# A graph layer with mixture of experts: destination terms spread by wide products and 32x32 transposes, and a reordered start of the experts

## The edit

Three parts. In the loop, ScalarE copies a group's 8 destination terms eight times side by side (`ad_wide`, 64 columns), TensorE uses this as the weights of two products that move 256 columns of `one_hotT` each, and VectorE turns the result with four 32x32-block transposes into [edge, term] in SBUF (`ad_edge`). The one-hot of the sums then reads its lane numbers in SBUF, and is made before the first logit step. In the router the tile numbers are copied to PSUM, and the expert of a tile is found by partition and turned by TensorE. The last two of the second-layer weights are loaded behind the first tiles' first-layer weights, and TensorE waits for them at its first use.

```diff
+COPIES = P // 2 // (2 * HEADS)
+QUAD = 32
+LEFT = 2
...
+                    def widen_terms(s):
+
+                        act.sem_inc(waited, 1)
+                        act.load([win_reg], win[0:1, bass.ds(s, 1)])
+                        k = act.snap(win_reg, min_val=0, max_val=NW - 1)
+                        act.activation(ad_wide[:, s % HOTS, :, :], adc[:, bass.ds(k, 1), :].broadcast_to((P, COPIES, 2 * HEADS)),
+                                       ACT.Copy).then_inc(ad_wide_ready, 1)
...
                     def spread(n, s, r):
 
-                        pe.load([win_reg], win[0:1, bass.ds(s, 1)])
-                        k = pe.snap(win_reg, min_val=0, max_val=NW - 1)
+                        pe.wait_ge(ad_wide_ready, n + 1)
                         pe.wait_ge(hotT_ready, n + 1 + AHEAD)
-                        for j in range(G):
-                            mm = pe.matmul(ad_bank[r % ADS][:, j * 2 * HEADS:(j + 1) * 2 * HEADS], one_hotT[:, r % HOTS, j, :],
-                                           flat(adc[:, bass.ds(k, 1), :]), start=True, stop=True)
+                        edges = one_hotT[:, r % HOTS, :, :].rearrange("p b (q e) -> p q b e", e=QUAD)
+                        for half in range(2):
+                            low = half * HALF
+                            mm = pe.matmul(ad_bank[r % ADS][low:low + HALF, 0:2 * P], flat(ad_wide[:, r % HOTS, :, :]),
+                                           edges[:, 2 * half:2 * half + 2, :, :], start=True, stop=True)
                         return mm
...
-                    def hot(s, r, place):
-
-                        dve.tensor_tensor(one_hot[:, r, :, :], lanes(place).unsqueeze(1).broadcast_to((P, G, P)),
+                    def hot(s, r):
+
+                        dve.tensor_tensor(one_hot[:, r, :, :], iota_row[:, :].unsqueeze(1).broadcast_to((P, G, P)),
...
-                        ad = ad_bank[r % ADS][:, 0:G * 2 * HEADS].rearrange("p (j a) -> p j a", j=G)
+                        ad = ad_edge[:, r % 2, :].rearrange("p (j c) -> p j c", c=QUAD)
                         some = z[:, r % 2, :, :]
-                        if part_no == 0:
+                        if part_no == -1:
+                            dve.wait_ge(ad_ready, n + 1)
+                            for q in range(P // QUAD):
+                                own = slice(q * QUAD, (q + 1) * QUAD)
+                                dve.transpose(ad_edge[own, r % 2, :],
+                                              ad_bank[r % ADS][own, q % 2 * P:(q % 2 + 1) * P]).then_inc(ad_turned, 1)
+                        elif part_no == 0:
                             dve.wait_ge(gather_done[r], ring_count(n, r))
-                            dve.wait_ge(ad_ready, n + 1)
+                            dve.wait_ge(ad_turned, n * 4 + 4)
...
                         weigh(n, r)
-                        if ahead >= 2:
-                            logits(n + 2, (r + 2) % RING, 0)
+                        logits(n + 2, (r + 2) % RING, -1)
                         if ahead >= 5:
-                            hot(s + 5, (r + 5) % RING, r + 2)
+                            hot(s + 5, (r + 5) % RING)
+                        logits(n + 2, (r + 2) % RING, 0)
...
-                    for e in range(NX - 2):
-                        second_layer(e)
-                    sp.wait_ge(zeros_ready, 1)
-                    sp.dma_start(out[N:N + SPARE, :], zeros[:, :]).then_inc(zeros_in, 16)
+                    for e in range(NX - 2 - LEFT):
+                        second_layer(sp, e)
                     sp.wait_ge(experts_ready, 1)
...
+                    act.activation(bank[4][:, 0:UT], tile_no[:, :], ACT.Copy).then_inc(numbers_ready, 1)
...
-                        dve.tensor_tensor(in_tile[m % PLACES], tile_no[:, :].unsqueeze(1).broadcast_to(grid),
+                        dve.tensor_tensor(in_tile[m % PLACES], bank[4][:, 0:UT].unsqueeze(1).broadcast_to(grid),
...
-                    v3.done(dve.tensor_tensor(past_e[:, :, :], tile_no[:, :].unsqueeze(2).broadcast_to(grid),
-                                              tiles_upto[:, :].unsqueeze(1).broadcast_to(grid), ALU.is_ge))
...
+                    v3.done(dve.tensor_scalar(past_e[:, :], tiles_upto[:, :], minus_lane[:, 0:1], 0.0, ALU.add, ALU.is_le))
...
+                    for e in range(NX - 2 - LEFT, NX - 2):
+                        second_layer(sp, e)
                     tiles(sp, step)
...
-                    pe.wait_ge(w2_in, 16 * NX)
...
+                            if f == 0 and isinstance(u, int) and u == 0:
+                                pe.wait_ge(w2_in, 16 * NX)
```

More of the change, by code:

```diff
@@ L122, in turning_steps @@
             s += 1
-        gates[s + 1] = k
+        s += 1
+        while s in mixes:
+            s += 1
+        gates[s] = k
     return turns, gates
@@ L205, in graph_layer @@
             z = sb(scope, "z", [P, 2, G, HEADS])
+            ad_wide = sb(scope, "ad_wide", [P, HOTS, COPIES, 2 * HEADS])
             late = flat(w2_sb[:, (NX - 2) * KF:NX * KF, :])
@@ L234, in graph_layer @@
             b_o = part(D)
+            ad_edge = b_o.rearrange("p (a c) -> p a c", a=2)
             xn = part(XN * D).rearrange("p (s d) -> p s d", s=XN)
@@ L334, in graph_layer @@
             g1 = Chain(sem("g1"))
-            lanes_ready = sem("lanes_ready")
             ad_bank, sum_bank = bank[0:4], bank[4:8]
             ADS, SUMS = len(ad_bank), len(sum_bank)
-            def lanes(r):
-                return ad_bank[r % ADS][:, 128:128 + P]
             def spare_of(r):
@@ L346, in gates_at @@
             def gates_at(r):
-                return ad_bank[r % ADS][:, 32:32 + G * NX].rearrange("p (t e) -> p t e", e=NX)
+                return ad_bank[r % ADS][:, 256:256 + G * NX].rearrange("p (t e) -> p t e", e=NX)
             def mixed_tile(s):
@@ L354, in alpha @@
             def alpha(r):
-                return ad_bank[r % ADS][:, 64:64 + G * HEADS].rearrange("p (j h) -> p j h", j=G)
+                return ad_bank[r % ADS][:, 0:G * HEADS].rearrange("p (j h) -> p j h", j=G)
             self_alpha = bank[7][:, 384:384 + NT * HEADS].rearrange("p (t h) -> p t h", t=NT)
@@ L393, in graph_layer @@
             ad_ready = sem("ad_ready")
+            ad_wide_ready = sem("ad_wide_ready")
+            ad_turned = sem("ad_turned")
             logit_step = sem("logit_step")
@@ L660, in off @@
                         act.activation(key_offs, keys[:, q % KEYS, s % KBLK, :], ACT.Abs, bias=minus_lane[:, :]).then_inc(key_off, 1)
+                    win_reg = act.alloc_register("act_win")
+                    def widen_terms(s):
[4 more added lines that the diff above has]
+                                       ACT.Copy).then_inc(ad_wide_ready, 1)
                     def hotT(n, r):
@@ L700, in step @@
                             act.wait_ge(ad_ready, n + FAR_ON - HOTS + 1)
+                            widen_terms(s + FAR_ON)
                             hotT(n + FAR_ON, r + FAR_ON)
@@ L709, in _ @@
                     with act.Fori(0, passes) as c:
+                        act.wait_ge(windows_ready, c * 2 + 2)
+                        act.sem_inc(waited, 1)
+                        act.wait_ge(pool_ready, 3)
                         for r in range(FAR_ON):
@@ L713, in _ @@
                                 act.wait_ge(ad_ready, c * NGRP + r - HOTS + 1)
+                            widen_terms(r)
                             hotT(c * NGRP + r, r)
@@ L822, in _ @@
                     passes = pe.value_load(passes_i[0:1, 0:1], min_val=1, max_val=MAXPASS)
-                    win_reg = pe.alloc_register("pe_win")
                     def spread(n, s, r):
-                        pe.load([win_reg], win[0:1, bass.ds(s, 1)])
-                        k = pe.snap(win_reg, min_val=0, max_val=NW - 1)
+                        pe.wait_ge(ad_wide_ready, n + 1)
                         pe.wait_ge(hotT_ready, n + 1 + AHEAD)
-                        for j in range(G):
-                            mm = pe.matmul(ad_bank[r % ADS][:, j * 2 * HEADS:(j + 1) * 2 * HEADS], one_hotT[:, r % HOTS, j, :],
-                                           flat(adc[:, bass.ds(k, 1), :]), start=True, stop=True)
+                        edges = one_hotT[:, r % HOTS, :, :].rearrange("p b (q e) -> p q b e", e=QUAD)
[3 more added lines that the diff above has]
+                                           edges[:, 2 * half:2 * half + 2, :, :], start=True, stop=True)
                         return mm
@@ L893, in _ @@
                     pe.wait_ge(pool_ready, 3)
-                    pe.wait_ge(lanes_ready, ADS)
                     with pe.Fori(0, passes) as c:
@@ L916, in _ @@
                         turn_last(INSIDE, inside + 2, bank[5][:, 0:D], True)
+                        for j in range(3):
+                            pe.wait_ge(xn2T_ready, copied_before(c, inside + (1, 1, 2)[j]))
+                            gates_of(bank[3][:, j * NX:(j + 1) * NX], xnT2[:, j, :])
```

(63 more changed lines are left out.)

## The computation

```python
xn = layernorm(x)
h = (xn @ W).reshape(n, 4, 64)
logits = leaky_relu(a_src[src] + a_dst[dst], 0.2)      # per edge and head
ex = exp(logits - seg_max[dst])
out = segment_sum(ex / segment_sum(ex)[dst] * h[src])  # per destination
x = x + relu(out + bias) + linear_attention(xn)
top_w, top_i = top_k(layernorm(x) @ Wg + bg, 2)
x = x + sum_e w_dense[:, e] * (gelu(xf @ W1[e] + b1[e]) @ W2[e] + b2[e])
```

## Where the time went without the edit

| | before |
|---|---|
| median of 3 runs | 1159.48 us (1154.07 to 1162.34) |
| profiled execution: time, span | 1158.63 us, 1156.8 us |
| PE busy | 925.5 us (80%) |
| PE weight load | 816.8 us (71%) |
| DVE busy | 498.4 us (43%) |
| ACT busy | 397.6 us (34%) |
| POOL busy | 558.0 us (48%) |

### Profiler output for the unedited kernel

One profiled execution on the slowest core, in us unless ns is written; L12 is line 12 of the kernel. 1 busy time (PEld: TensorE's weight loads), 2 busy tenths in 40 slices (PEclk: granted clock), 3 DMA queues, 4 the chain that ended last, 5 costly groups with the idle time before them and its releaser, 6 DMA issues. The chain is left out here.

```text
span 1156.8 us, 18625 instructions
## 1 busy us (share of the span) xinstructions
PE 925.5 (80%) x5126; PEld 816.8 (71%) x5127; DVE 498.4 (43%) x1357; ACT 397.6 (34%) x1098; POOL 558.0 (48%) x572
## 2 busy tenths in 40 slices
PE   6948686878778677766668376599999999999995
PEld 5847665667567556655457365489999999999994
DVE  5757463655548456556457366801111111111110
ACT  4516232324324223422433232443333333333331
POOL 2164666666566666666656630423333333333331
PEclk8986977667787777877768767789999999999998
DMA  6342444445344444534434422956666656666661
GB/s 202 103 117 83 116 112 114 112 108 163 101 116 130 124 116 130 143 103 136 135 103 114 127 72 88 359 146 183 180 182 180 181 178 180 181 180 181 181 182 19
DMA packets 76492, 163.67 MB, mean 141 GB/s; under 512 B 11535, under 2 KB 40867, under 8 KB 76305
## 3 DMA queue, kind: packets, MB, share of 16 engines
q0 software_dynamic: 30144, 69.30, 25.2%
q1 hardware_dynamic: 45729, 93.15, 23.7%
q10 hardware_dynamic: 560, 0.52, 0.1%
HBM read 145.95 MB, written 16.99 MB: 141 GB/s over the span
## 5 line engine op out<-in xcount | busy, mean ns | idle before, releaser
L568 POOL DMA_INDIRECT gathered<-h_table,src_row x416 | 401.6, 965 | 227.1 <-issue 119.5
L887 PE MATMUL bank<-gathered,one_hot 128*128 128x260 f32 x832 | 288.3, 495 | 94.9 <-issue 66.1
L887 PEld LDWEIGHTS bank<-gathered,one_hot 128*128 128x128 f32 x832 | 198.4, 248 | 153.4 <-issue 116.4
L1682 ACT ACTIVATE hiddenT<-bank,b_slot 128x128 f32<-128x128 f32 x424 | 121.1, 369 | 241.6 <-PE bank L1717 241.4
L1660 POOL DMA_INDIRECT out<-y,add_index x53 | 84.4, 1593 | 242.8 <-DVE read_index L1750 120.1
L1717 PEld LDWEIGHTS bank<-xgT,acc 128*128 128x128 f32 x1696 | 198.9, 193 | 2.6
L1717 PE MATMUL bank<-xgT,acc 128*128 128x128 f32 x1696 | 199.1, 276 | 0.0
L1735 PE MATMUL bank<-w_sb,hiddenT 128*128 x848 | 192.2, 380 | 0.0
L831 PEld LDWEIGHTS bank<-adc,w_sb 128*128 128x128 f32 x832 | 136.0, 228 | 61.3 <-issue 51.8
L1735 PEld LDWEIGHTS bank<-w_sb,hiddenT 128*128 128x128 f32 x848 | 157.0, 190 | 19.8
L831 PE MATMUL bank<-adc,w_sb 128*128 x832 | 122.2, 267 | 46.5 <-issue 46.1
(11 more groups left out here) (237 smaller groups left out, 663.9 us busy)
## 6 DMA issues: line engine op xcount, KB each, us to landing
acc<-in_L_ffn_W SPq DMA_DIRECT2D x53, 1024.0 KB
w_sb<-key_table SPq DMA_DIRECT2D x52, 256.0 KB
w_sb<-in_L_ffn_W SPq DMA_DIRECT2D x8, 1024.0 KB, 12.4
gathered<-h_table,src_row POOLq DMA_INDIRECT x416
h_table<-acc SPq DMA_DIRECT2D x25, 130.0 KB, 2.1
out<-w_sb SPq DMA_DIRECT2D x5, 512.0 KB
xn_table<-w_sb SPq DMA_DIRECT2D x5, 512.0 KB
xs<-in_x SPq DMA_DIRECT2D x3, 640.0 KB, 10.5
```

Of the source, the lines that this page charges most:

```text
L568: pool.indirect_dma_start(gathered[:, r, j, :], None, h_table, bass.IndirectOffsetOnAxis(ap=src_row[:, t:t + 1], axis=0)).then_inc(gather_ ...
L887: mm = pe.matmul(sum_bank[r % SUMS][:, 0:ROW], one_hot[:, r, j, :], gathered[:, r, j, :], start=(j == 0), stop=(j == G - 1))
L1682: op = act.activation(hiddenT[:, k, g * P:(g + 1) * P], bank[1 + 2 * k + half][:, f * P:(f + 1) * P], ACT.Gelu, bias=b1_slot[:, k, g:g + 1])
```

## Measured

Slower: a run takes 1.5% more time than it did.

| | before | after |
|---|---|---|
| median of 10 runs | 1160.3 us (1152.12 to 1163.43) | 1176.03 us (1169.75 to 1183.93) |
| profiled execution: time, span | 1158.63 us, 1156.8 us | 1173.36 us, 1171.3 us |

The changed kernel is slower: ratio 1.0147, 95% interval 1.0113 to 1.0182, some 15.7 us.

What follows compares the result with a forecast made beforehand. The prediction took the edge loop as paced by GpSimd's gathers and unchanged by the change; with about 3 us saved in the router, 1159 - 3 = 1156 us, range 1125 to 1200.

Steps and rivals of the forecast that it cites:

- VectorE's new work is held by its waiting: Edge loop: four transposes out of PSUM, 1.6 us a group, just fit into VectorE's 2.1 us of waiting for gathers.
- the loop paced by the gathers alone: Edge loop: GpSimd's four gathers, 5.0 us of a 6.0 us group, set the pace; the change leaves them alone.
- TensorE comes out even: Edge loop: eight short products, 1.2 us a group, become four long passes, 1.4 us: about even.
- shorter pauses in TensorE's issue in front of the sums: Edge loop: fewer TensorE instructions may shorten the broken issue, 63.0 us before the sums; no saving was counted.
- The router: Router: VectorE's comparison falls from 0.91 toward 0.46 us, eight times, and the expert comparison shrinks; about 3 us go.
- the reordered weights save little: Experts: reordered weights save little, as the first expert product started right behind its gathered rows; no size given.
- The other side: Edge loop: VectorE drains late, frees the ring late; a third of 1.6 us, 55 us, giving 1211; slower by over 1%: 0.33.

## Afterwards

### Why the prediction was wrong

The prediction was 1156 us, 3 us faster; measured were 15.7 us slower, still inside the stated range but on its other side. The main cause is the four 32x128 transposes a group that the change gives VectorE. They were put alone into the kernel before, with nothing else of the change, and it took 1172.14 us instead of 1158.87 (ratio 1.013, interval 1.0109 to 1.0151); with the loop's part of the change taken out of the changed kernel, it took 1162.34 instead of 1176.03. 13.3 us appear and 13.7 go.

**That VectorE's new work is held by its waiting: the step that failed.** The prediction set 1.6 us of transposes a group against 2.1 us of mean waiting for gathers, and put their cost at nothing. The sizes were about right: a transpose took 313 ns, not 411, so four take 1.25 us of engine time a group (104 groups: 130.1 us busy) and 1.34 us from the first start to the last end; of those 130 us only some 13 came to the end. Two things in the step were wrong.

First, the wait was read as one for gathers. It was one for TensorE's spread, the products that bring the destination terms to the edges. In the kernel with the transposes alone, the transposes wait for the spread only, and 79.5 us of waiting marked remote stand before them, while the logit step behind them, which waits for the gathers, has 3.0 us of idle time before it in 86 groups. The trace of the kernel before says the same: when each of the 22 waits marked remote ended, the last packet of the group's gathers had been moved 14 to 25 us earlier, and an update of the spread's semaphore lay 0.1 us back. In the long ones of these waits TensorE issued its products slowly, with pauses that the profile puts down to nothing it shows; lines of one such stretch, and the logit step whose wait ends with it (start, duration, operation, and in brackets the idle time before and its releaser):

```profile
413.50 0.37 PE L861 MATMUL bank<-ident,w_sb 128*128 128x128 f32 x1 [1.82 <-issue]
...
416.29 0.59 PE L887 MATMUL bank<-gathered,one_hot 128*128 128x260 f32 x1 [2.41 <-issue]
...
417.71 0.59 PE L887 MATMUL bank<-gathered,one_hot 128*128 128x260 f32 x1 [0.82 <-issue]
...
419.82 2.92 PE L887 MATMUL bank<-gathered,one_hot 128*128 128x260 f32 x5 [1.52 <-issue]
...
424.75 0.61 PE L831 MATMUL bank<-adc,w_sb 128*128 x3 [0.81 <-issue]
...
424.88 0.17 DVE L1161 TENSOR_TENSOR z<-gathered,bank 128x16 f32<-128x16 f32 x1 [13.52 <-remote]
```

What slows TensorE in such stretches no run here tells. Nor was the loop paced by the gathers alone: GpSimd itself waited 79.4 of the 510 us for sums that free ring places (59.0 marked remote and 20.4 put down to the sums; its loop has no other wait), and 89.4 us with the transposes alone.

Second, a mean wait is no reserve for each group. In the kernel before, VectorE stood still for up to 16.7 us at a time and then took the waiting groups one after another every 3.2 us. With the transposes alone such a row runs at 4.6 us a group (weighings at 403.97, 408.57 and 413.15 us), and in the changed kernel at 5.3 us; there the one-hot no longer stands between the logit steps, which may be the other 0.7 us, but was not tried alone. The timeline of the changed kernel (start, duration, operation) in such a row:

```profile
404.38 1.22 DVE L1202 TENSOR_TENSOR gathered<-gathered,bank 128x1024 f32<-128x1024 f32 x1
...
405.52 1.34 DVE L1185 STREAM_TRANSPOSE w_sb<-bank 32x128 f32<-32x128 f32 x4
...
406.89 0.69 DVE L1159 TENSOR_TENSOR one_hot<-iota_row,beyond 128x512 f32<-128x512 f32 x1
407.17 1.24 POOL L574 DMA_INDIRECT gathered<-h_table,src_row  x1 [0.30 <-issue]
407.50 0.17 DVE L1190 TENSOR_TENSOR z<-gathered,w_sb 128x16 f32<-128x16 f32 x1
408.04 0.17 DVE L1193 SCALAR_TENSOR_TENSOR z<-z 128x16 f32<-128x16 f32 x1
408.57 0.88 DVE L1171 TENSOR_TENSOR acc<-acc,bank 64x260 f32 x2 [0.36 <-issue]
...
409.69 1.22 DVE L1202 TENSOR_TENSOR gathered<-gathered,bank 128x1024 f32<-128x1024 f32 x1
```

From one weighing (L1202) to the next pass 5.31 us, with short gaps only, and the next two periods are 5.30 and 5.31 us. GpSimd's four gathers with their issue take 5.3 us (three of 0.95, one of 1.24, four times 0.30). So VectorE, which could catch up before, now goes no faster than the gathers, and what it has fallen behind it can hardly make good. The kernel before in a like row:

```profile
403.67 1.22 DVE L1173 TENSOR_TENSOR gathered<-gathered,bank 128x1024 f32<-128x1024 f32 x1
...
406.88 1.22 DVE L1173 TENSOR_TENSOR gathered<-gathered,bank 128x1024 f32<-128x1024 f32 x1
...
410.15 1.21 DVE L1173 TENSOR_TENSOR gathered<-gathered,bank 128x1024 f32<-128x1024 f32 x1
```

How the loss lies along the loop differs between the traces, and which wait carries how much of it was not settled.

- The gathers' stretch, from the start of group 8's to that of the last group's, took 561.0 us before and 566.8 with the transposes alone, but 562.8 in the changed kernel.
- From the issue of the last gather to the start of the last weighing passed 25.7 us before and 24.6 with the transposes alone, but 30.3 in the changed kernel (676.89 to 702.61, 686.12 to 710.70 and 682.35 to 712.70). So this end belongs to the changed loop as a whole and not to the transposes by themselves.
- The first weighing came at 106.1 and 106.2 us in the two kernels without transposes (before, and with the loop's part taken out) and between 107.0 and 110.7 us in the four with them (changed, with the old order of the weights, transposes doubled, transposes alone). In the changed kernel and in that with the transposes alone (110.2 and 109.5 us) some 2 us of this lie ahead of the first transpose: fifty products of the linear attention took 7.9 and 8.1 us there, and 6.0 in the kernel before.

With the transposes of the changed kernel doubled, 105.9 us more came to the end in the one run made, four fifths of the 130.8 us of added work: little room was left.

**That TensorE comes out even: wrong, but without effect.** The prediction had 1.2 us a group before and 1.4 after. The four passes of 256 columns took 79.1 us in the whole trace, where the eight short ones had taken 122.2, 0.76 against 1.17 us a group. The 43 us saved bought nothing that the runs show; TensorE waits for VectorE's weighing instead: 106.6 us between 180 and 690 us, against 20.3 before. The hope for shorter pauses in TensorE's issue in front of the sums (63.0 us before, 54.9 after) came true to 8 us. VectorE's waits for the spread fell from 177.2 to 8.7 us marked remote, but VectorE's own work had taken their place.

**The router: right.** The comparison takes 0.43 to 0.46 us, and the stretch from the router's start to the first row index fell by 2.6 us (32.2 to 29.6), where 3 were predicted. The other traces agree: 32.2 us with the old router in the kernel with the transposes alone, and 29.7, 29.7 and 28.9 in three more with the new one.

**That the reordered weights save little: they cost.** The prediction saw that the first expert product had started right behind its gathered rows, and did not ask what a load queued just ahead of them would do. The changed kernel issues two 1 MB loads at 755.93 us and the first gather of expert rows at 756.95; the rows are used 7.5 us after the gather's issue instead of 3.5, and the stretch from the first row index to the end is 8.0 us longer. With the old order restored 3.6 of these 8.0 us came back in the trace, and 4.4 us in the median (1171.59 against 1176.03; 3.1 us by the ratios to the kernel before, whose intervals overlap). What holds the other 4 us was not tried. A possible reason, argued only: the shorter router and its first gathers now fall closer to the end of the 8 MB of weights that are loaded at the same time.

So the loss divides into 13.7 us for the loop's part and 3.5 us for all the rest (router -2.6, experts +8.0 in the profile, the rest within the scatter of the runs). Their sum, 17.2 us, is more than the 15.7 measured directly because the kernel before was 1.4 us faster in the runs beside the experiments.

**The other side.** As the strongest way to a slower kernel the prediction named just this, VectorE filled to the pace of the gathers and freeing the ring late, but priced it at a third of the transposes, 55 us. It was a tenth. The direction was in the text as the rival; the main line had counted the same rows to zero. Of its mechanism, the late freeing of the ring shows with the transposes alone (GpSimd's wait for sums 89.4 us against 79.4), but not between 180 and 690 us of the changed kernel (73.2).

### What to carry to other kernels

Before a wait is counted as room, find out which of the awaited things ended it: a wait that stood beside the gathers was one for TensorE here. Work added to an engine whose mean wait is larger than this work can still cost time: look at how the waits are spread (here 22 waits of up to 16.7 us were stalls followed by bursts, not 2.1 us of room a group), and compare the new time per item in a burst with the pace of the producer. To price it on the chip, add the bare work to the old kernel with its output unread, and double it in the new one; the pair shows how much room was left. When a load is moved, look at which small gather that something waits for is issued just behind it.

### What the runs showed of the hardware

**The granted clock rose in the first half of the loop.** Windows of 180 to 300, 300 to 450 and 450 to 600 us (busy time of each engine, mean granted clock, DMA share, GB/s), first of the kernel before, then of the changed one:

```profile
180.00:300.00 120.00, 94.06 (x348) 75.62 (x348) 64.70 (x163) 35.96 (x83) 77.46 (x81) 0.67 0.43 118
300.00:450.00 150.00, 113.01 (x497) 94.52 (x496) 83.36 (x206) 48.43 (x118) 96.73 (x103) 0.75 0.44 120
```

```profile
180.00:300.00 120.00, 72.68 (x273) 45.74 (x274) 94.69 (x242) 42.73 (x107) 78.80 (x81) 0.87 0.42 115
300.00:450.00 150.00, 101.28 (x405) 64.06 (x403) 121.99 (x310) 55.52 (x145) 100.95 (x102) 0.86 0.46 123
```

TensorE was given 0.87 and 0.86 instead of 0.67 and 0.75 with less work to do, and the kernel was slower all the same; from 450 to 600 us both have about the same (0.74 and 0.75).

**A gather's issue slows beside a VectorE operation that reads two operands in SBUF.** In the timeline of the changed kernel above, the gather that GpSimd starts while VectorE makes the one-hot (L1159, both operands in SBUF now) takes 1.24 us, the others 0.95. It is the start that counts: in the whole trace 36 gathers began in the first 0.5 us of a one-hot, and 35 of them took 1.04 to 1.45 us, while the 56 that were already running when a one-hot began took 0.95. Over the loop the mean went from 965 to 985 ns (401.6 to 409.9 us), and where the one-hot read PSUM, in the kernel before, all the gathers beside it took 0.94 to 0.95. The Trainium skill, page "GPSIMD Engine Reference", section "1. Specifications", states that GpSimd shares its SBUF interfaces with VectorE and contends with instructions of two SBUF inputs; the trace agrees, with about 0.3 us for an operation of 0.69 us.

**The size of a small transpose.** A 32x128 transpose of float32 from PSUM to SBUF took 313 ns. The Trainium skill, page "VectorE: DVE Perf Modes", section "The three transpose paths", gives 311 ns for 128x128 in bf16. No run here has that form; in float32 and out of PSUM a quarter of that area took as long, and the four together 1.34 us.

**A wait marked remote can be one for an engine of the same core.** VectorE's 177.2 us marked remote in the kernel before ended with updates of the semaphore that TensorE's spread raises. What spaced out TensorE's products in those stretches (pauses of 0.8 to 2.4 us in the lines above) stayed open.
